# Layer 0's opening: scores of all tiles before the W0 products, one scaling from PSUM, row scores broadcast by TensorE

**Trace summary.** One profiled execution on the slowest core, in us unless ns is written; L12 is line 12 of the kernel. 1 busy time (PEld: TensorE's weight loads), 2 busy tenths in 40 slices (PEclk: granted clock), 3 DMA queues, 4 the chain that ended last, 5 costly groups with the idle time before them and its releaser, 6 DMA issues.

```text
span 619.4 us, 9536 instructions; the slowest of 8 cores (616.4 to 619.4 us)
## 1 busy us (share of the span) xinstructions
PE 589.2 (95%) x3510; PEld 195.9 (32%) x3510; DVE 569.0 (92%) x883; ACT 433.8 (70%) x942; POOL 3.6 (1%) x8
## 2 busy tenths in 40 slices
PE   4599999989899989989999999999999999999997
PEld 3425323223223223223322233332232233332324
DVE  6799797997999699999999999999999999999775
ACT  3977889787867658653868867855956888666432
POOL 0000000000000000000000000000000000000001
PEclk9799999989899989999999999999999999999999
DMA  8999999999999953000003000000000000000000
GB/s 258 296 339 300 336 342 342 304 344 339 310 342 348 326 190 138 2 1 1 1 2 123 15 0 2 1 1 1 2 1 1 1 1 1 2 0 2 2 1 12
DMA packets 11765, 77.84 MB, mean 126 GB/s; under 512 B 2137, under 2 KB 2169, under 8 KB 3138
## 3 DMA queue, kind: packets, MB, share of 16 engines
q1 hardware_dynamic: 11714, 77.18, 37.3%
HBM read 76.88 MB, written 0.29 MB: 125 GB/s over the span
## 4 chain that ended last, share of the span: by engine, by line
PE 56%; DMA 20%; DVE 11%; ACT 7%; issue 5%; POOL 0%; DVEq 0%; SPq 0%; ACTq 0%; POOLq 0%
PE ps L1540 33%; DMA raw<-in_adj 19%; PE ps L1547 17%; ACT pos L389 4%; DVE T L881 3%; DVE T L1014 3%; PE ps L1577 1%; DVE T0s L1014 1%; ACT bt L482 1%; PE ps L1342 1%; PE ps L1229 1%; DMA xs<-in_x 1%; PE ps L1219 1%; POOL O L369 0%; DVE stat L786 0%
## 5 line engine op out<-in xcount | busy, mean ns | idle before, releaser
L1014 DVE SCALAR_TENSOR_TENSOR T<-R,th,M 128x512 f32<-128x512 f32 x336 | 226.8, 739 | 1.3 <-PE ps L1540 1.1
L881 DVE SCALAR_TENSOR_TENSOR T<-r,th,pos 128x1024 f32<-128x1024 f32 x128 | 157.6, 1275 | 16.3 <-ACT pos L389 11.9
L636 ACT ACTIVATE Ws<-h,bt 128x64 f32<-128x64 f32 x512 | 130.7, 336 | 54.7 <-PE ps L1547 30.7
L1540 PE MATMUL ps<-T,Ws 128*64 128x512 f32 x672 | 153.5, 602 | 0.1
L389 ACT ACTIVATE pos<-raw 128x2048 bf16<-128x2048 int32 x64 | 121.0, 1907 | 39.1 <-DMA raw<-in_adj 38.7
L1342 PE MATMUL ps<-T,wh 128*64 128x512 f32 x512 | 125.4, 625 | 7.6 <-DVE T L881 7.6
L1014 DVE SCALAR_TENSOR_TENSOR T0s<-R,th,M 128x512 f32<-128x512 f32 x176 | 120.1, 740 | 6.7 <-PE ps L1547 6.7
L1547 PE MATMUL ps<-T,bt 128*32 128x512 f32 x672 | 80.3, 597 | 2.1 <-DVE T L1014 2.1
L1540 PE MATMUL ps<-T0s,Ws 128*64 128x512 f32 x352 | 80.5, 597 | 0.1
L1540 PEld LDWEIGHTS ps<-T,Ws 128*64 128x64 f32 x672 | 46.2, 138 | 101.7 <-issue 95.2
L626 ACT ACTIVATE M<-Mt,onesF 128x512 bf16<-128x512 bf16 x64 | 46.2, 722 | 37.1 <-DVE T L1014 22.7
(11 more groups left out here) (218 smaller groups left out, 279.4 us busy)
## 6 DMA issues: line engine op xcount, KB each, us to landing
raw<-in_adj SPq DMA_DIRECT2D x64, 1024.0 KB, 19.4
R<-row_scores SPq DMA_DIRECT2D x3, 2048.0 KB, 9.2
r<-layer_row_scores SPq DMA_DIRECT2D x3, 512.0 KB, 21.7
xs<-in_x SPq DMA_DIRECT2D x2, 512.0 KB, 5.2
A0s<-in_qkv SPq DMA_DIRECT2D x1, 390.0 KB
bt<-in_a SPq DMA_DIRECT2D x1, 256.0 KB
row_scores<-sT SPq DMA_DIRECT2D x1, 144.0 KB
bt<-in_Pw SPq DMA_DIRECT2D x1, 128.0 KB
```

Source lines behind the costliest of these rows:

```text
L636: w = nc.scalar.activation(Ws[:, u, h, :], h0[:, jt, :], ACT.Copy, scale=dd[:, jt, S * H + h:S * H + h + 1])
L881: nc.vector.scalar_tensor_tensor(out=T0[:, num % TS, :], in0=r0[:, p % 2, :], scalar=th0[:, jt:jt + 1], in1=pos[:, (p * NG1 + jt // UJ) % ...
L1014: p = nc.vector.scalar_tensor_tensor(out=T[u][:, h, :], in0=R[g % 2][:, h, :], scalar=th[:, jt, S * H + h:S * H + h + 1], in1=M[:, u, :], ...
L1540: last = nc.tensor.matmul(ps[p0:p0 + F, 3 * Q + hh // 2, :], Ws[:, u, h, :], T[u][:, h, :], start=(jt == j0), stop=(jt == j1 - 1))
```

**Old kernel.**

| what | value |
|---|---|
| time, median of 3 runs | 621.29 us (620.92 to 621.59) |
| profiled execution, its own time | 621.25 us |
| its span (slowest core, core 7) | 619.4 us |
| TensorE busy | 589.2 us (95%) |
| VectorE busy | 569.0 us (92%) |
| ScalarE busy | 433.8 us (70%) |
| chain that ended last, by engine | PE 56%, DMA 20%, DVE 11%, ACT 7%, issue 5% |
| read from HBM | 76.88 MB |
| first score tile of layer 0 | 25.51 us |
| first product with it (L1342) in the chain | 28.24 us |

**Task.**

```python
h = relu(layernorm(x))
Wh = h @ W
e = (Wh @ a_src)[:, None] + (Wh @ a_dst)[None, :]
e = where(e > 0, e, 0.2 * e)
attention = softmax(where(adj > 0, e, -9e15), axis=1)
x = x + elu(attention @ Wh)
```

**Change tried.** The engines' order in the opening is new. The two score columns of every tile are now computed by products of their own (`scores_h`, 4 columns each), before any W0 product, and scaled into the small tile `sd`; the maximum is taken from it. The W0 products keep only the 64 value columns of each tile, stay unscaled in four PSUM banks and are scaled once, by `rd`, the product of the norm's factor and `d0e`, in four VectorE operations (`values0`), three of which lie between score tiles of the first pass. ScalarE scales no values any more. Row scores reach all partitions by TensorE transposes of a broadcast column, in each pass for the next one, and ScalarE evicts them by halves; the store to DRAM and the three loads are gone. The first class conversion moves behind the third score tile. TensorE does 24 products of the identity with itself at the start and 8 more before the first product of layer 0; nothing reads them.

```diff
@@ -299,27 +295,12 @@
...
-            def load_rows1(p):
-                if p >= 2:
-                    sp.wait_ge(t0_made, (p - 1) * NT)
-                src = s1_dram[p * IB2:(p + 1) * IB2, :].rearrange("t i -> (t i)")
-                sp.dma_start(r0[:, p % 2, :], src.partition_broadcast(P)).then_inc(rrow_ld[p % 2], 16)
...
                     sp.dma_start(pb[:, :], Pb.partition_broadcast(P)).then_inc(ld_pb, 16)
-                if u == RS + 4:
-                    sp.wait_ge(srow_sb, 1)
-                    sp.dma_start(s1_dram, srow[:, :]).then_inc(srow_st, 16)
-                if u == RS + 6:
-                    sp.wait_ge(srow_st, 16)
-                    load_rows1(1)
-                if u >= 4 * NG1 and u % (2 * NG1) == 0:
-                    load_rows1(u // (2 * NG1))
                 if u >= RS:
@@ -389,60 +370,45 @@
...
-            def rows_r(p):
-                r = r0[:, p % 2, :]
-                if p == 0:
-                    act.wait_ge(rrow_ps, 1)
-                    nc.scalar.activation(r[:, 0:CH], ps[:, 5, :], ACT.Relu, bias=dm[:, 1:2]).then_inc(rrow_z, 1)
-                else:
-                    act.wait_ge(rrow_ld[p % 2], 16 * ((p + 1) // 2))
-                    nc.scalar.activation(r, r, ACT.Relu, bias=dm[:, 1:2]).then_inc(rrow_z, 1)
-                act.wait_ge(rrow_z, p + 2)
-                nc.scalar.activation(r, r, ACT.Exp, scale=-(1.0 - SLOPE)).then_inc(rrow_done, 1)
-            def values0(t0, t1):
-                for t in range(t0, t1):
-                    nc.scalar.activation(W0e[:, t, :], W0e[:, t, :], ACT.Copy, scale=d0e[:, t:t + 1]).then_inc(w0e_s, 1)
+            def rows_half(p, half):
+                r = r0[:, p % 2, half * CH:(half + 1) * CH]
+                act.wait_ge(rrow_ps, 2 * p + half if p > 0 else 1)
+                if p > 0:
+                    act.wait_ge(t0_made, (p - 1) * NT)
+                nc.scalar.activation(r, ps[:, 2 if p > 0 else 5, :], ACT.Relu, bias=dm[:, 1:2]).then_inc(rrow_z, 1)
+            def rows_exp(p):
+                act.wait_ge(rrow_z, 2 * p + 2)
+                nc.scalar.activation(r0[:, p % 2, :], r0[:, p % 2, :], ACT.Exp, scale=-(1.0 - SLOPE)).then_inc(rrow_done, 1)
...
-            h0_transposed(0)
-            h0_transposed(1)
             act.wait_ge(w0T_ps, 1)
             nc.scalar.activation(w0T[:, :], ps[0:F, 4, 0:F], ACT.Copy).then_inc(w0T_sb, 1)
-            ln_square(0, 0, NT // 2)
             act.wait_ge(wa_ps, 1)
...
                 nc.scalar.activation(w0b[half, t, F:F + 2], ps[half, 4, F:F + 2], ACT.Copy).then_inc(wa_sb, 1)
+            ln_square(0, 0, NT // 2)
+            h0_transposed(0)
+            h0_transposed(1)
             ln_square(1, NT // 2, NT)
...
             cast(0)
-            act.wait_ge(rr_made, 1)
-            for c in range(ACT_WH, NI):
-                act.wait_ge(wh_ps, c + 1)
-                for b in range(IB):
-                    t = c * IB + b
-                    nc.scalar.activation(wh[:, t, :], ps[:, WH_BANK[c], b * (F + 2):(b + 1) * (F + 2)], ACT.Copy,
-                                         scale=stat[:, 2, t:t + 1]).then_inc(wh_sa, 1)
             cast(1)
...
             nc.scalar.activation(th0[:, :], d0[:, :], ACT.Exp, scale=1.0 - SLOPE).then_inc(dexp, 1)
-            rows_r(0)
             nc.scalar.activation(d0e[:, :], d0[:, :], ACT.Exp, scale=SLOPE).then_inc(dexp, 1)
-            cast(2)
-            cast(3)
-            act.wait_ge(srow_ps, 1)
-            nc.scalar.activation(srow[:, :], ps[0:NT, 4, 0:P], ACT.Copy).then_inc(srow_sb, 1)
-            cast(4)
-            cast(5)
-            act.wait_ge(dexp, 2)
+            rows_half(0, 0)
+            rows_exp(0)
+            for u in range(2, 2 * PN):
+                cast(u)
@@ -566,8 +530,11 @@
...
                         t_out(1)
-                    if p < NP - 1 and g == 6:
-                        rows_r(p + 1)
+                    if p < NP - 1 and g == 3:
+                        rows_half(p + 1, 0)
+                    if p < NP - 1 and g == 5:
+                        rows_half(p + 1, 1)
+                        rows_exp(p + 1)
                 else:
@@ -842,32 +809,29 @@
...
             dve.wait_ge(rr_made, 1)
-            for c in range(ACT_WH):
-                dve.wait_ge(wh_ps, c + 1)
-                nc.vector.tensor_tensor(wh[:, c * IB:(c + 1) * IB, :],
-                                        ps[:, WH_BANK[c], 0:IB * (F + 2)].rearrange("p (t f) -> p t f", f=F + 2),
-                                        stat[:, 2, c * IB:(c + 1) * IB].unsqueeze(2).to_broadcast([P, IB, F + 2]), ALU.mult)\
-                    .then_inc(wh_sb, 1)
-            dve.wait_ge(wh_sb, ACT_WH)
-            dve.wait_ge(wh_sa, (NI - ACT_WH) * IB)
-            nc.vector.tensor_reduce(dm[:, 0:1], wh[:, :, F + 1], AX.X, ALU.max).then_inc(dmax_in, 1)
+            dve.wait_ge(sd_ps, 1)
+            nc.vector.tensor_tensor(sd[:, :, :], ps[:, 4, P:P + 2 * NT].rearrange("p (t c) -> p t c", c=2),
+                                    stat[:, 2, :].unsqueeze(2).to_broadcast([P, NT, 2]), ALU.mult).then_inc(sd_sb, 1)
+            dve.wait_ge(sd_sb, 1)
+            nc.vector.tensor_reduce(dm[:, 0:1], sd[:, :, 1], AX.X, ALU.max).then_inc(dmax_in, 1)
             dve.wait_ge(dmax_tr, 1)
-            nc.vector.tensor_reduce(dtop[:, :], ps[0:1, 7, 0:P], AX.X, ALU.max).then_inc(dmax_top, 1)
+            nc.vector.tensor_reduce(dtop[:, :], ps[0:1, 4, 2 * P:3 * P], AX.X, ALU.max).then_inc(dmax_top, 1)
             dve.wait_ge(dmax_ps, 1)
-            link(nc.vector.tensor_copy(dm[:, 1:2], ps[:, 7, P:P + 1]))
-            nc.vector.tensor_scalar(d0[:, :], wh[:, :, F + 1], dm[:, 1:2], None, ALU.subtract).then_inc(dshift, 1)
-            def values0(t0, t1):
-                dve.wait_ge(dexp, 2)
-                nc.vector.tensor_tensor(W0e[:, t0:t1, :], W0e[:, t0:t1, :],
-                                        d0e[:, t0:t1].unsqueeze(2).to_broadcast([P, t1 - t0, F]), ALU.mult)\
-                    .then_inc(w0e_v, 1)
+            link(nc.vector.tensor_copy(dm[:, 1:2], ps[:, 4, 3 * P:3 * P + 1]))
+            nc.vector.tensor_scalar(d0[:, :], sd[:, :, 1], dm[:, 1:2], None, ALU.subtract).then_inc(dshift, 1)
+            def values0(k):
+                dve.wait_ge(wh_ps, (2, 4, 8, 8)[k])
+                dve.wait_ge(rd_made, 1)
+                t0, t1 = (0, G8, 3 * G8, 2 * G8)[k], (0, G8, 3 * G8, 2 * G8)[k] + G8
+                nc.vector.tensor_tensor(W0e[:, t0:t1, :], ps[:, WH_BANK[k], :].rearrange("p (t f) -> p t f", f=F),
+                                        rd[:, t0:t1].unsqueeze(2).to_broadcast([P, G8, F]), ALU.mult).then_inc(w0e_v, 1)
             dve.wait_ge(rrow_ps, 1)
             nc.vector.tensor_scalar(r0[:, 0, CH:2 * CH], ps[:, 6, :], dm[:, 1:2], 0.0, ALU.add, ALU.max).then_inc(rrow_z, 1)
-            dve.wait_ge(raw_ld[0], 16)
-            classes(0).then_inc(code_v, 1)
-            dve.wait_ge(dexp, 1)
+            dve.wait_ge(dexp, 2)
+            nc.vector.tensor_tensor(rd[:, :], stat[:, 2, :], d0e[:, :], ALU.mult).then_inc(rd_made, 1)
+            values0(0)
@@ -936,8 +900,8 @@
...
                     if p == 0 and jt in VALUES0_AT:
-                        values0(*VALUES0_AT[jt])
-                    if p == 0 and jt > 0 and jt % UJ == 0:
+                        values0(VALUES0_AT[jt])
+                    if p == 0 and (jt == 2 or jt > 0 and jt % UJ == 0):
                         dve.wait_ge(raw_ld[2 * (jt // UJ) % RS], 16 * (2 * (jt // UJ) // RS + 1))
@@ -1221,50 +1185,80 @@
...
-            def w_h(c):
-                pe.wait_ge(hT_sb, c // 2 + 1)
+            ORDER_WH = (0, 1, 2, 3, 6, 7, 4, 5)
+            def scores_h(g):
+                pe.wait_ge(hT_sb, g + 1)
                 pe.wait_ge(wa_sb, 2)
                 pe.wait_ge(zeroed, 2)
+                for q in range(4 * g, 4 * g + 4):
+                    last = nc.tensor.matmul(ps[:, 4, P + 4 * q:P + 4 * q + 4], h0T[:, q, :], w0b[:, :, F:F + 2], start=True,
+                                            stop=True)
+                return last
+            def w_h(k):
+                c = ORDER_WH[k]
                 for q in range(2):
-                    last = nc.tensor.matmul(ps[:, WH_BANK[c], 2 * q * (F + 2):2 * (q + 1) * (F + 2)],
-                                            h0T[:, 2 * c + q, :], w0b[:, :, :].rearrange("p t f -> p (t f)"), start=True,
-                                            stop=True)
+                    last = nc.tensor.matmul(ps[:, WH_BANK[k // 2], (2 * (c % 2) + q) * P:(2 * (c % 2) + q + 1) * P],
+                                            h0T[:, 2 * c + q, :], w0b[:, :, 0:F], start=True, stop=True)
                 last.then_inc(wh_ps, 1)
-            def rows_s():
-                pe.wait_ge(wh_sb, 2)
-                for t in range(IB2):
-                    last = nc.tensor.matmul(ps[:, 5 + t // IB, t % IB * P:(t % IB + 1) * P],
```

(84 more changed lines are left out.)

**After the run.** Faster: a run takes 1.1% less time than it did.

The changed kernel takes 614.07 us (median of 4 runs, 612.46 to 615.01) against 621.11 us for the kernel before (620.4 to 621.59): a ratio of 0.9885, 95% interval 0.9862 to 0.9908, 7.0 us less. The spans of its cores in the profiled execution (615.01 us) run from 608.5 to 613.2 us; the slowest is core 1. Now and then an execution falls into a slower state with a lower clock on some cores, and all times here are of the others.

The account below looks back on a forecast made before the run. Layer 0 was taken as bound by a serial opening, then adjacency loads on full DMA engines. 5 to 9 us less from the queue, 0 to 2 kept back by VectorE, taken as 7: 614.3 us, range 609.0 to 618.5.

Parts of the forecast that it names:

- The sum: Whole kernel: 5 to 9 us less from the queue, VectorE's own work keeping back 0 to 2 us; 7 us taken.
- 5 to 9 us from the queue: Layer 0's adjacency queue: three 512 KB broadcast loads go, 4.6 us for their bytes plus slow stretches around them.
- the stretches around the loads run slowly by themselves: Stretches holding the second and third broadcast loads move 313 and 311 GB/s beside 347: up to 2 us more each.
- The first score tile about 3 us earlier: Layer 0's start: evictions and most product time leave the chain, 4 to 5 us, less 1 to 2 us on TensorE.
- The first part: Layer 0's start: separate small score products remove the scaled evictions and most product time from the chain, 4 to 5 us.
- The second part: Layer 0's start: four W0 product pairs queue on TensorE ahead of the row scores, paying back 1 to 2 us.
- the opening alone would matter little: Layer 0: the earlier first tile alone gains little, since from 48 us the chain is mostly adjacency loads.
- VectorE would follow the faster queue: Layer 0: VectorE idles 0.2 to 2.7 us per 20 us stretch, so can follow, though not by much more.
- The ways to a slower time: Layer 0: transposes hold up TensorE and VectorE while the late class conversion starves the queue, 624 us; slower given 0.05.
- TensorE held up by the row transposes of each pass: Each pass: eight row transposes and waits on PSUM bank 2 delay TensorE's in-order queue, then VectorE; part of 624 us.
- a queue starved by the late first class conversion: Layer 0's start: conversion some 2 us later frees the first raw buffer late and starves the queue; part of 624 us.

**Why the prediction was right, and where a step was off.**

**The main cause: the three broadcast loads of row scores left the adjacency's queue.** With the new row path put alone into the kernel before, it took 613.7 us where the kernel before took 621.2 us and the full change 613.0 us on the same chip. With the opening changed alone it took 622.3 us. And with three loads of 512 KB added to the changed kernel, which nothing read and nobody waited for, it took 620.5 us: 7.5 of the 8.2 us were back. That is the slowest core; in the mean span of the cores 5.6 of 7.9 us were back, so the store of the row scores and the waits of the old path, or the tensor its loads read, have a share as well.

**The sum.** Forecast were 5 to 9 us from the queue, of which VectorE would keep back 0 to 2 us, 7 us in all, 614.3 us. The last adjacency load was issued 7.6 us earlier (200.5 to 192.9 us, median core), 0.7 us was kept back (the last score tile of layer 0 comes 6.9 us earlier), and the time fell by 7.0 us to 614.07 us. That it met the forecast within 0.3 us is luck in part: the terms had ranges of several us, and the four executions run from 612.46 to 615.01 us. It came about as follows. The loads' 1.57 MB take 4.6 us at 340 GB/s. Beside that, the cores moved 331.5 GB/s from 30 to 190 us before and 339 after (medians of the cores), 1.2 MB in 160 us, 3.5 us. Together 8.1 us, against 7.6 seen. That the stretches around the loads run slowly by themselves was read rightly from 313 and 311 GB/s beside 347; the added loads brought 317 and 310 GB/s back on a core that moved 338 and 340 without them. The stretch of the first load, whose low rate the forecast left out, was the same: 300 to 304 GB/s from 45 to 60 us on all cores before, 329 to 346 after. The Trainium skill, HBM Reference, section Specifications (TRN2), gives about 358 GB/s as a core's share of its memory; the 340 to 347 GB/s of an undisturbed stretch agree with a queue that runs just under it.

**The first score tile about 3 us earlier.** This term was mis-sized: 1.95 us on the median core (25.6 to 23.65 us). Forecast were 4 to 5 us from the evictions and products taken off the chain, less 1 to 2 us for the W0 products that stand ahead of the row scores. The first part is what failed. The maximum of the column scores was taken only 2.95 us earlier (21.6 to 18.6 us, medians of the cores). Before, it followed 4.2 us behind the norm's factor, which VectorE computes; after, only 0.5 us behind it, so on seven cores this factor became the limit. And the factor itself came 1.0 us later (17.1 to 18.1 us): VectorE waits 0.84 us for ScalarE's second square on core 0, which now stands behind two evictions, and did not wait there before. The second part held at its lower end: from the maximum to the first tile it took 4.0 us before and 5.0 us after.

On one core, the slowest of the profiled execution, the first tile came at 28.8 us after 24.0 us, so 4.8 us later. TensorE's sixteen score products took 6.8 us there and 3.9 us on core 0, at a granted clock that the records put at 0.50 from 14 to 26 us.

**That the opening alone would matter little.** Right, and it is less than little: alone it made the kernel 1.1 us slower, and on top of the row path it gave 0.7 us, within the uncertainty, although the first tile came 2.4 us earlier there. Where did they go? Two thirds were gone by the fifth tile, which began at 30.5 us with the whole change and at 31.3 us with the row path alone (medians of the cores). VectorE's work had only moved behind the first tile. Some of its instructions on core 6, with the row path alone and then with the whole change (start us, us, what):

```profile
23.94 1.22 DVE L284 TENSOR_SCALAR code<-raw 128x2048 int8<-128x2048 int32 x1
25.85 1.28 DVE L865 SCALAR_TENSOR_TENSOR T<-r,th,pos 128x1024 f32<-128x1024 f32 x1 [0.70 <-ACT d0e L421]
28.92 3.67 DVE L865 SCALAR_TENSOR_TENSOR T<-r,th,pos 128x1024 f32<-128x1024 f32 x3
```

```profile
23.55 2.48 DVE L845 SCALAR_TENSOR_TENSOR T<-r,th,pos 128x1024 f32<-128x1024 f32 x2 [0.41 <-ACT r L384]
27.74 1.22 DVE L284 TENSOR_SCALAR code<-raw 128x2048 int8<-128x2048 int32 x1
30.07 0.68 DVE L828 TENSOR_TENSOR W0e<-ps,rd 128x512 f32<-128x512 f32 x1
30.67 1.27 DVE L845 SCALAR_TENSOR_TENSOR T<-r,th,pos 128x1024 f32<-128x1024 f32 x1
```

The class conversion (`code`), which stood ahead of the first tile, stands behind the third, and the scalings of the values between the tiles are longer. From its first tile to 60 us VectorE never waits on core 6 of the changed kernel. Later the lead was back, 2.2 us at the 65th of the 128 tiles, and it was lost again: 0.9 us at the 97th tile, 0.4 us at the last one, and the last adjacency load was issued at 192.1 against 192.25 us. The queue runs from 3.7 us on and is not started earlier by an earlier tile, and by its end the two kernels were level. What took the lead at the 65th tile away was not separated.

**VectorE would follow the faster queue.** It did, and what kept something back was more likely TensorE. From 190 to 240 us, at the end of layer 0, VectorE waited 2.2 us for TensorE on the median core, 0.7 us before. The products of layer 0 are 74% of core 0's chain from 40 to 205 us, 74 to 85% on three other cores and 0 to 44% on the other four; before they were at most 29% on any. This is what was waited for on core 0 of the changed kernel from 30 to 205 us (us in total, times, longest us):

```profile
ACT pos L370 <- DMA raw<-in_adj: 22.0, 26, 1.7
DVE T L845 <- PE ps L1344: 5.5, 7, 1.5
DVE T L845 <- PE ps L1335: 4.8, 5, 1.9
```

Queue and TensorE are now nearly level in layer 0. A still faster queue should therefore bring less than this one did, which no run tried.

**The ways to a slower time.** Named were TensorE held up by the row transposes of each pass, and a queue starved by the late first class conversion, 624 us. The transposes and the waits on their PSUM bank cost nothing that can be seen: the kernel with them and with the old opening has the full gain. The conversion began 4.1 us later on the median core (23.7 to 27.8 us), and not some 2 us later. That starved the queue on one core and not on the seven others, which moved 321 to 355 GB/s from 30 to 36 us at a DMA share of 0.99 or more. On the late core it began at 33.0 us, and the queue ran partly dry (DMA share and GB/s are the last two numbers):

```profile
30.00:36.00 6.00, 4.04 (x30) 1.20 (x28) 6.00 (x8) 5.88 (x4) 0.00 (x0) 1.00 0.76 243
```

That core issued its last adjacency load at 195.4 us, 2.7 us behind the median of the others. So this way to a slower time is real where the first tile comes as late as 28.8 us.

**What to carry to other kernels.**

In a stretch that waits for a full load queue, price every other transfer in that queue by its bytes and by the rate of the stretch around it: 1.57 MB that looked like 4.6 us cost the slowest core 7.5 us and the mean core 5.6 us. Data that an idle slot of another engine can spread (here 24 transposes) need not travel through memory at all. An earlier start is worth little where work has only moved behind it and a queue that it does not start earlier sets the end: 2.4 us became 0.7 us. A late start can still cost, once it keeps that queue's buffers full. And a test that puts a transfer back must not also put its wait in a new place.

**What the runs showed of the hardware that I had not expected.**

- The DMA engines show a share of 1.00 both when they move 340 GB/s and when they move 310 to 317 with a 512 KB load among the adjacency loads. A full share does not say that the queue runs at its full rate. Nor is every slow stretch one with such a load: with the new row path and the old opening the cores moved 320 to 333 GB/s from 160 to 180 us, at 1.00, without any. Why is open.
- The added loads, which read an input, often slowed one core of two neighbours more than the other. In the profiled execution the even cores moved 310 to 333 GB/s in the stretches of the second and third load and the odd ones 335 to 357; cores 1, 3 and 5 ended at 613.1 to 613.9 us and the even ones at 617.1 to 617.3 (core 7 had a late opening). Which one loses changes from run to run: in another execution cores 0, 2 and 4 took 612.1 to 614.0 us and cores 1, 3 and 5 617.1 to 617.7. The spans of neighbours differ by 3.6 us on average over these runs and by 1.3 us in the changed kernel. The Trainium skill, HBM Reference, section Specifications (TRN2), says that the two cores of a memory domain share its bandwidth. A split of this kind agrees with that if neighbouring cores are such a pair, which no run here shows. Why loads from the scratch tensor slow all eight (310 to 319 GB/s with the old row path back in the changed kernel) is open.
- The same opening runs at two speeds. In one execution seven cores began their first score tile at 23.0 to 23.7 us and one at 28.8 us. Of the 48 cores in six profiled executions with the products of the identity four were that late (28.1 to 28.8 us); without them three of eight were late (26.8 to 28.7 us). Six executions against one do not show that the products are the reason. Core 1, the late one, in the changed kernel (granted clock third from the end):

```profile
8.00:14.00 6.00, 4.43 (x35) 3.85 (x35) 5.64 (x6) 3.92 (x8) 0.00 (x0) 0.91 1.00 305
14.00:20.00 6.00, 6.00 (x29) 6.00 (x30) 3.30 (x13) 4.28 (x4) 0.00 (x0) 0.50 0.99 319
20.00:26.00 6.00, 6.00 (x27) 5.55 (x28) 0.84 (x4) 0.00 (x0) 0.00 (x0) 0.50 1.03 209
```

  Half the clock is the lower of the two levels, 1.2 GHz, granted here after a stretch in which TensorE was busy for 4.4 of 6 us (5.4 of 6 us on core 0, where the records give 0.79 and 0.92 as the means of the two stretches behind it). The Trainium skill, TensorE: Matmul & The Clock Gate, section What's actually happening, names these two states and ties them to how busy TensorE was; the late core agrees with the two levels. The core with 6.83 us in the run without identity products shows a granted clock of 1.00 beside products that take twice as long, so there the durations were the better witness.
